# Attention as one stream of tile units, third routing spread in it, small one-hot operations, signed owner ids

### Which function is being tuned?

```python
def attn(x, Qw, Kw, Vw):                      # causal, x: 4 x 512 x 128
    Q, K, V = x @ Qw, x @ Kw, x @ Vw
    s = einsum('bqd,bkd->bqk', Q, K) / sqrt(128) + causal_mask
    return einsum('bqk,bkd->bqd', softmax(s), V)

def ffn(x, router_w, w1, w2):                 # 8 experts, the best 2 for each token
    xf = x.reshape(-1, 128)
    probs = softmax(xf @ router_w.T)
    topv, topi = top_k(probs, 2)
    topv = topv / (topv.sum(-1, keepdims=True) + 1e-9)
    cw = (one_hot(topi, 8) * topv[..., None]).sum(1)
    h = gelu(einsum('td,edh->teh', xf, w1))   # 128 -> 512
    y = einsum('teh,ehd->ted', h, w2)         # 512 -> 128
    return einsum('te,ted->td', cw, y).reshape(x.shape)

x = x + 0.5 * ffn(layernorm(x), router_w, w1, w2)
x = x + attn(layernorm(x), Qw, Kw, Vw)
x = x + 0.5 * ffn(layernorm(x), router_w, w1, w2)
```

### What was edited?

Attention becomes one sequence of 16 units, batch after batch, over five banks, with queries and values of a batch written in turn to one bank. VectorE's maxima, finishes, statistics, joins of the second group's rows and the third routing are put into one hand-written order. ScalarE normalises batches 2 and 3 and copies the values. Each one-hot table is made by 32 operations of one pick and tile each (block table and row table) in place of three or four wide ones. In the last layer a row's owner is a signed id (sign for first or second pick), so that one table gives the row to fetch and the row to write; row 0 of `xn_rows2` is a spare. The third table's matrix products and the fourth routing's logits stand behind the last attention unit; the fourth routing's first part stands ahead of the last layer's blocks, and GpSimd writes two packs of final rows (three blocks) instead of three packs (six blocks) before it goes on to the 30 later fetches.

```diff
+            return bank[u % UNIT_BANKS]
+
+        def unit_of(u):
+
+            return u % HALF, u // HALF
...
+        LAST_RANKS_BESIDE, LAST_ROWS_BESIDE = 2, 8
+        LAST_PIECES = (3, 3, 4, 5, 6, 7, 8, 9)
+        PICK_STEPS = 16
...
+                    pool.iota(signed_row[g][:, k, :], [[sign, GT]], base=sign * (g * GT * P + 1),
+                              channel_multiplier=sign * GT).then_inc(late_consts, 1)
...
-            for n in range(PACKS, sure_end(1) - 1):
+            for n in range(PACKS, sure_end(1) - 2):
                 store_final(n)
             for n in range(sure_end(1), ALL_PACKS):
                 gather_in(n)
-            for n in range(sure_end(1) - 1, ALL_PACKS):
+            for n in range(sure_end(1) - 2, ALL_PACKS):
...
+            def normalise_late(b):
+
+                sc.wait_ge(mean_scaled, b)
+                for t in range(HALF):
+                    n = (b - 2) * HALF + t
+                    nc.scalar.activation(xa[1][:, n, :], xs[:, GT + n, :], ACT.Identity, bias=offset_mean[:, n:n + 1],
+                                         scale=rstd[:, GT + n:GT + n + 1]).then_inc(normed_late, 1)
...
-                wide = [P, TOP * GT, n]
-                yield from following(v.tensor_tensor(in_block[:, :, 0:n], any_block_no[:, first:first + n].unsqueeze(1).to_broadcast(wide),
-                                                     slot_block[:].rearrange("p k t -> p (k t)").unsqueeze(2).to_broadcast(wide),
-                                                     ALU.is_equal))
-                if r >= GROUPS:
-                    v.tensor_tensor(block_rows16[:, :, 1, 0:n], in_block[:, :, 0:n],
-                                    pick_no[:].rearrange("p k t -> p (k t)").unsqueeze(2).to_broadcast(wide), ALU.mult)
-                yield from following(v.tensor_tensor(block_rows16[:, :, 0, 0:n], in_block[:, :, 0:n],
-                                                     token_row[g][:].rearrange("p k t -> p (k t)").unsqueeze(2).to_broadcast(wide),
-                                                     ALU.mult))
-                yield True
+                if r == GROUPS:
+                    dve.wait_ge(late_consts, 2 * GROUPS + 1)
+                owner = (token_row if r < GROUPS else signed_row)[g]
                 for k in range(TOP):
-                    v.tensor_tensor(at_row16[:, k * GT:(k + 1) * GT, :],
-                                    col_no[:].unsqueeze(1).to_broadcast([P, GT, P]),
-                                    slot_row[:, k, :].unsqueeze(2).to_broadcast([P, GT, P]),
-                                    ALU.is_equal).then_inc(one_hots, 1)
-                    yield True
+                    for t in range(GT):
+                        v.tensor_scalar(block_rows16[:, k * GT + t, 0:n], block_no16[:, first:first + n],
+                                        slot_block[:, k, t:t + 1], owner[:, k, t:t + 1], ALU.is_equal, ALU.mult)
+                        in_row = v.tensor_scalar(at_row16[:, k * GT + t, :], col_no16[:], slot_row[:, k, t:t + 1], None,
+                                                 ALU.is_equal)
+                        if t == GT - 1:
+                            in_row.then_inc(one_hots, 1)
+                            yield True
...
-            def route_third():
-                yield from pick(2)
-                yield from scale_shifted(2)
-                yield from place_first(2)
-                yield from slots_of_picks(2)
-                yield from experts_of(PHASE_STARTS[1], SURE_BLOCKS, seg_end[:, 0:E], 2)
-                yield True
-                yield from one_hot(2)
+            def table_third():
                 dve.wait_ge(rows_written, 3)
-                yield from following(v.tensor_copy(row_so_far[:].rearrange("p c n -> p (c n)"), row_ps[:, 0:2 * MAX_BLOCKS]))
-                v.tensor_copy(row_in[1][:, 0:SURE_BLOCKS], row_so_far[:, 0, 0:SURE_BLOCKS]).then_inc(rows_known, 1)
-                yield True
-                yield from final_rows_of(row_so_far[:, 0, 0:SURE_BLOCKS], row_so_far[:, 1, 0:SURE_BLOCKS], 0, SURE_BLOCKS)
+                yield from following(v.tensor_copy(row_so_far[:], row_ps[:, 0:MAX_BLOCKS]))
+                sure = row_so_far[:, 0:SURE_BLOCKS]
+                v.scalar_tensor_tensor(row_in[1][:, 0:SURE_BLOCKS], sure, -1.0, sure, ALU.mult,
+                                       ALU.max).then_inc(rows_known, 1)
+                yield from final_rows_of(row_so_far[:, 0:SURE_BLOCKS], 0, SURE_BLOCKS)
                 yield from leave_for_second()
...
             def route_last():
-                yield from pick(3)
-                yield True
                 yield from place_second(3)
                 yield from slots_of_picks(3)
                 yield from one_hot(3)
+                yield from experts_later(1)
                 dve.wait_ge(rows_written, 4)
-                v.tensor_tensor(row_in[1][:, SURE_BLOCKS:MAX_BLOCKS], row_ps[:, 0:both],
-                                row_so_far[:, 0, SURE_BLOCKS:MAX_BLOCKS], ALU.add).then_inc(rows_known, 1)
-                v.tensor_copy(row_in[1][:, MAX_BLOCKS:SHARED_BLOCKS], row_ps[:, both:LATER_BLOCKS]).then_inc(rows_known, 1)
-                yield True
-                yield from experts_later(1)
-
-            def finals_last():
-                codes = row_ps[:, LATER_BLOCKS:2 * LATER_BLOCKS]
-                v.tensor_tensor(code_known_f[:, 0:both], codes[:, 0:both], row_so_far[:, 1, SURE_BLOCKS:MAX_BLOCKS], ALU.add)
-                v.tensor_copy(code_known_f[:, both:LATER_BLOCKS], codes[:, both:LATER_BLOCKS])
-                v.tensor_tensor(row_known_f[:, 0:both], row_ps[:, 0:both], row_so_far[:, 0, SURE_BLOCKS:MAX_BLOCKS], ALU.add)
-                yield from following(v.tensor_copy(row_known_f[:, both:LATER_BLOCKS], row_ps[:, both:LATER_BLOCKS]))
-                yield from final_rows_of(row_known_f[:], code_known_f[:], SURE_BLOCKS, LATER_BLOCKS)
+                v.tensor_tensor(signed_known[:, 0:both], row_ps[:, 0:both], row_so_far[:, SURE_BLOCKS:MAX_BLOCKS], ALU.add)
+                yield from following(v.tensor_copy(signed_known[:, both:LATER_BLOCKS], row_ps[:, both:LATER_BLOCKS]))
+                v.scalar_tensor_tensor(row_in[1][:, SURE_BLOCKS:SHARED_BLOCKS], signed_known[:], -1.0, signed_known[:],
+                                ALU.mult, ALU.max).then_inc(rows_known, 1)
+                yield True
+                yield from final_rows_of(signed_known[:], SURE_BLOCKS, LATER_BLOCKS)
...
+                b, x = 2 * a, GT * a
+                turn_batch("attend", b)
+                queries(b)
+                score(x)
+                score(x + 1)
+                values(b)
+                score(x + 2)
+                transpose_probs(x)
+                score(x + 3)
+                transpose_probs(x + 1)
+                mix(x)
+                transpose_probs(x + 2)
+                mix(x + 1)
+                turn_batch("attend", b + 1)
+                transpose_probs(x + 3)
+                mix(x + 2)
+                queries(b + 1)
+                if a:
+                    ranks(2)
+                score(x + 4)
+                score(x + 5)
+                values(b + 1)
...
+                mix(x + 6)
+                mix(x + 7)
...
             combine_and_count(0, pair_of(3))
-            rest(rstd_of(HALF, HALF))
-            rest(normalise_half(NORM_OF_ATTEND[0], 1))
-            copy_values(0)
-
-            attend(0, lambda u: combine_and_count(1, pair_of(u // 2 - 2)) if u in (4, 6) else None)
-            for q in range(2, 4):
-                combine_and_count(1, pair_of(q))
-            rest(rstd_of(0, TILES))
-            rest(normalise(NORM_OF_ATTEND[1]))
-            third_route = route_third()
-            for _ in range(3):
-                next_part(third_route)
-            copy_values(1)
-            for _ in range(3):
-                next_part(third_route)
-            attend(1, lambda u: next_part(third_route) if u in THIRD_PIECES else None)
-            rest(third_route)
+            second_norm = chain(rstd_of(HALF, HALF), normalise_batch(1))
+            advance(second_norm, 6)
+            maxima(0)
+            advance(second_norm, 3)
+            maxima(1)
+            rest(second_norm)
+            maxima(2)
+            maxima(3)
+            finish(0)
+            finish(1)
+            count_unit(0)
+            finish(2)
+            count_unit(1)
+            maxima(4)
+            maxima(5)
+            finish(3)
...
+            finish(7)
+            count_unit(6)
+            rest(rstd_of(GT, HALF))
+            rest(scaled_means(0, HALF))
+            count_unit(7)
+            join(1, 4)
+            join(1, 5)
+            third = chain(in_turns(pick(2), rstd_of(0, GT)), scale_shifted(2), place_first(2), slots_of_picks(2),
+                          experts_of(PHASE_STARTS[1], SURE_BLOCKS, seg_end[:, 0:E], 2), one_hot(2))
+            advance(third, 3)
+            maxima(8)
```

(130 more changed lines are left out.)

429 lines of the change are left out of this document (207 added, 222 removed).

### What did one profiled run look like?

One profiled execution on the slowest core, in us unless ns is written; L12 is line 12 of the kernel. 1 busy time (PEld: TensorE's weight loads), 2 busy tenths in 40 slices (PEclk: granted clock), 3 DMA queues, 4 the chain that ended last, 5 costly groups with the idle time before them and its releaser, 6 DMA issues.

```text
span 291.6 us, 5626 instructions
## 1 busy us (share of the span) xinstructions
PE 222.6 (76%) x1839; PEld 205.2 (70%) x1839; DVE 148.8 (51%) x587; ACT 125.2 (43%) x243; POOL 165.8 (57%) x196
## 2 busy tenths in 40 slices
PE   7439899999999986996385769991899999995000
PEld 7438799899899973675153468891889999995000
DVE  5898663314214574789826976785252111215105
ACT  3146527595466411651032257422476655530000
POOL 4446527777547716760710027947777777777730
PEclk9656999999999997998577999998599999999555
DMA  6992213233622321210010001021212241126325
GB/s 191 360 270 105 59 38 89 79 79 102 79 59 74 92 82 36 57 54 0 2 72 1 0 11 54 20 100 38 56 54 54 53 53 55 53 61 212 99 81 171
DMA packets 21787, 23.37 MB, mean 80 GB/s; under 512 B 3240, under 2 KB 16816, under 8 KB 21760
## 3 DMA queue, kind: packets, MB, share of 16 engines
q1 hardware_dynamic: 16832, 12.72, 14.0%
q0 software_dynamic: 4768, 9.77, 13.7%
q10 hardware_dynamic: 160, 0.53, 0.5%
HBM read 14.75 MB, written 8.26 MB: 79 GB/s over the span
## 4 chain that ended last, share of the span: by engine, by line
PE 36%; POOL 22%; issue 19%; DVE 16%; DMA 5%; ACT 1%; POOLq 0%; DVEq 0%; ACTq 0%
PE bank L1213 14%; PE bank L1227 13%; POOL xb L435 10%; POOL final_rows L457 10%; DVE xs L985 3%; PE bank L1201 2%; DMA xb<-xn_rows,row_in 2%; POOL xn L418 2%; DVE at_row L805 2%; PE bank L1166 1%; DVE xT_pack L938 1%; DMA y_rows<-final_rows 1%; PE bank L1149 1%; DVE stats L642 1%; PE bank L1273 1%
## 5 line engine op out<-in xcount | busy, mean ns | idle before, releaser
L435 POOL DMA_INDIRECT xb<-xn_rows,row_in x78 | 74.1, 951 | 60.8 <-issue 48.4
L1213 PE MATMUL bank<-xT_pack,w_block 128*128 128x128 f32 x624 | 84.8, 281 | 5.1 <-DVE xT_pack L938 5.1
L1213 PEld LDWEIGHTS bank<-xT_pack,w_block 128*128 128x128 f32 x624 | 77.4, 196 | 7.5 <-DVE xT_pack L938 7.5
L1227 PE MATMUL bank<-w_sb,act 128*128 x624 | 81.3, 277 | 0.4 <-ACT act L513 0.4
L1227 PEld LDWEIGHTS bank<-w_sb,act 128*128 128x128 f32 x624 | 75.7, 194 | 0.8 <-issue 0.8
L513 ACT ACTIVATE act<-bank 128x512 f32<-128x512 f32 x78 | 46.7, 598 | 62.9 <-PE bank L1213 62.7
L507 ACT COPY w_block<-w_sb 128x512 f32 x78 | 47.1, 614 | 14.3 <-issue 7.5
L457 POOL DMA_INDIRECT final_rows<-y_last,final_row x39 | 38.9, 997 | 14.4 <-issue 11.3
L938 DVE COPY xT_pack<-bank 128x256 f32<-128x256 f32 (+3 forms) x33 | 15.6, 473 | 57.3 <-PE bank L1201 56.8
L446 POOL DMA_INDIRECT y_rows<-slots_out,slot_of x32 | 30.2, 944 | 21.5 <-DMA slots_out<-yb_pack 12.4
L418 POOL TENSOR_SCALAR xn<-xs,moments,rstd 128x128 f32<-128x128 f32 x24 | 19.1, 806 | 17.6 <-DVE rstd L667 17.6
(11 more groups left out here) (169 smaller groups left out, 239.7 us busy)
## 6 DMA issues: line engine op xcount, KB each, us to landing
w_sb<-in_L_ffn_w SPq DMA_DIRECT2D x8, 512.0 KB, 8.2
y_rows<-final_rows SPq DMA_DIRECT2D x8, 256.0 KB, 4.0
xn_rows<-xn SPq DMA_DIRECT2D x3, 512.0 KB, 2.6
xb<-xn_rows,row_in POOLq DMA_INDIRECT x78, 2.6
xs<-in_L_attn_x SPq DMA_DIRECT2D x4, 256.0 KB, 3.7
out<-xs SPq DMA_DIRECT2D x8, 128.0 KB, 1.8
slots_out<-yb_pack SPq DMA_DIRECT2D x7, 128.0 KB
slots_out<-yb_pack SPq DMA_DIRECT2D x4, 192.0 KB
```

The costliest lines, as they stand in the source:

```text
L435: pool.indirect_dma_start(xb[:, b, :], None, tokens, bass.IndirectOffsetOnAxis(ap=row_in[m][:, b:b + 1], axis=0)).then_inc(x_fetched[n], 16)
L1213: mm = nc.tensor.matmul(h_of(c)[:, q * P:(q + 1) * P], w1_block[c % WIDE_BUFS][:, q * P:(q + 1) * P], xT_pack[n % 2][:, j * P:(j + 1) * P] ...
L1227: mm = nc.tensor.matmul(y_ps[n % 2][:, j * D:(j + 1) * D], act[c % WIDE_BUFS][:, q * P:(q + 1) * P], w2_sb[:, bass.ds(at + q * D, D)], sta ...
```

### What were the times without the change?

| | |
|---|---|
| median time | 293.52 us |
| the profiled execution's own time | 293.4 us |
| its span in the profile | 291.6 us |
| busy: TensorE / VectorE / ScalarE / GpSimd | 222.6 / 148.8 / 125.2 / 165.8 us |
| chain of waits, by engine | TensorE 36%, GpSimd 22%, issue 19%, VectorE 16%, DMA 5% |
| GpSimd indirect fetches, both layers | 78, 951 ns each |
| GpSimd indirect writes of final rows | 39, 997 ns each |
| 107.3 to 172.6 us (end of layer one to the last layer's first fetch) | TensorE busy 45.2 us, VectorE 46.6, ScalarE 22.0 |
| 207 to 265 us (of the last layer) | TensorE busy 56.8 us, GpSimd 44.0 |

### What was predicted before the run?

GpSimd's queue of indirect DMAs was taken to bound the last layer, VectorE and latency attention. The terms -2.5 - 2 + 1.5 us, or somewhat better with fewer stalls, led to 289.5 us, range 283 to 296.

### Did it help?

Slower: a run takes 8.4% more time than it did.

The kernel became slower: 319.07 us (median of 4 runs, 316.75 to 319.50) against 293.38 us (4 runs) for the kernel before, a ratio of 1.0844 (95% interval 1.0786 to 1.0902).

What follows compares the result with a forecast made beforehand.

Steps and rivals of the forecast that it cites:

- -2.5 us for attention: Attention's end to the last layer's first fetch: the fetch comes near 170 instead of 172.6, a gain of 2 to 3 us.
- +1.5 for the one-hots: Start of the first layer: 32 small operations take 5 to 6 us where the old set took 3.5, about 1.5 later.
- fewer stalls: End of the sum: the total could come out somewhat better if the attention stream stalls less; no size given.
- 49 us of VectorE work and 5 us of stalls: Attention from the first maximum, near 111.5 us: this work and these stalls put the last unit's end near 166.
- The last layer's term: Last layer: with the fourth routing ahead of the blocks, GpSimd's idle time shrinks by some 2 us.
- GpSimd's queue sets the end: Last layer: indirect DMAs at 1.25 us each without a gap; the end moves with the first fetch, plus at most 3.3 us.
- The third table behind the last unit: After attention: the third table's products, now behind the last turns and logits, add another 4 to 5 us before the first fetch.
- The first maximum: Start of attention: without the wait for both batches it comes some 7.5 us earlier, near 111.5 us instead of 119.0.
- The way to the other side that was named: Stalls at each batch's start, attention ending near 171, first fetch at 176, one-hots costing 2 us: 298 us; slower had 0.25.

### Why was the prediction wrong?

The kernel was forecast faster, at 289.5 us, and took 319.07. (The forecast's three terms, -2.5 us for attention, -2 for the last layer and +1.5 for the one-hots, come to 290.5; the last 1 us stood on fewer stalls, and there were more.) Two causes make most of the loss, each shown by a run. The small one-hot operations: with the wide ones put back alone the kernel took 306.35 us, 12.7 less. And the place of the third routing in VectorE's order: with it taken earlier, and nothing else changed, the kernel took 311.28 us, 7.8 less. With both it took 301.86, a ratio of 1.0194 to the kernel before instead of 1.0844.

What failed:

- **Attention was not 49 us of VectorE work and 5 us of stalls.** This is the step with the largest error. From VectorE's first maximum to its finish of the last attention unit it took 68.3 us, and the last unit ended at 187.8 us, not near 166. VectorE was busy for 45.0 us of it, so the work was not priced too low: the 5 us of stalls were 23.3, waits and short gaps together. The kernel before already had 13.8 (42.1 us busy of 55.9). A sum of VectorE's operations with a little for stalls does not see what stands behind a wait. The finish of unit 10 ended 7.5 us after that of unit 9, because TensorE had batch 3's transposes in front of unit 10's product, and those waited for VectorE's reciprocal root and ScalarE. VectorE stood for 3.9 us before that finish, while the rest of the third routing's choice of experts (its picks) lay behind it in the order. Batch 3's scores stood behind the ranks (TensorE's counts of the picks), and the ranks behind the picks. The slots and the one-hots were then made one after another at the end, from 174 to 187.4 us. Taking the same routing earlier, with the same 45 us of VectorE work, took 6.5 us out of the time from the first maximum to the last layer's first fetch.
- **The one-hots were priced right and counted once.** The prediction held that 32 small operations take 5 to 6 us where the wide set takes 3.5; they took 5.9. But it charged 1.5 us, at the start of the first layer alone, where the difference was 2.4. There are four tables, and in the changed order all of them were waited for: with the wide ones put back, the first fetch came 2.4 us sooner after the table's start, the tenth another 3.9, attention was 2.8 shorter and the last layer's tenth fetch came 2.5 sooner after its first. In that last place TensorE had finished the layer's second pack by 209.5 us, but VectorE copied it at 216.5, behind its one-hots (to 214.1 us) and the expert numbers of the later blocks (another 2.3 us); GpSimd stood for 7.3 us before its second final write. With the small operations and the signed ids put into the old order the loss was 8 us (303.57 us, ratio 1.0271).
- **TensorE's clock was left out.** Its granted clock was 0.59 to 0.74 between 140.6 and 171.1 us, so that for more than half of that time it stood at the lower of its two levels (1.2 GHz, half of 2.4), with TensorE waiting between short pieces of work. With idle products put at these waits it was 0.83 to 1.00, and the kernel took 313.33 us, 5.7 less. The Trainium skill says (TensorE: Matmul & The Clock Gate, "What's actually happening") that the throttled state is the default and that activity releases it; this trace agrees, as the clock rose with nothing but idle products added. This gain cannot be added to the two others: taking the routing earlier raised the mean granted clock from the first maximum to the last unit as well, from 0.80 to 0.86.
- **The last layer's term had the wrong sign.** 2 us were to come from less idle time of GpSimd. From the first to the tenth fetch it took 28.5 us, as before, though three writes of 1.25 us fewer stood there, as GpSimd's longest wait there grew from 2.8 to 7.3 us. The three writes were put behind the late fetches, where the queue has no gap to speak of, and the tenth fetch to the last write took 82.9 us instead of 78.6. With wide one-hots the first part does gain (26.0 us), but the second part gives it back (83.5).

What held: GpSimd's queue sets the end, so that the end followed the first fetch of the last layer. That moved 19.1 us, the queue's end 23.3; from the tenth fetch to the last write the queue's steps came 1.27 us apart on average, as before. TensorE is close behind it: the chain that ended last runs through its products from 222.8 to 286.5 us. The third table behind the last unit was put at 4 to 5 us and took 3.9. The first maximum does come sooner after layer one: 73.6 us after the tenth fetch instead of 77.9, 4.4 us where 7.5 were forecast. But layer one itself was late by that much, for its one-hots, so the first maximum stood at 119.5 us, where VectorE's timeline before has 118.9.

The way to the other side that was named (stalls at each batch's start, one-hots) has causes of the right kind, at 298 us; it took both at a fraction of their size, and the place of the routing is not in it.

Still open: the 1.9% that the kernel with wide one-hots and the earlier routing is slower than before (1.35% with batch 3's normalisation taken earlier as well, its interval overlapping the other). Its stage times put it on attention (58.5 us where it was 55.9), on the third table behind the last unit and on the three late writes; none of these was undone by itself.

### What carries over to other kernels?

Before a wide operation is split into many small ones, measure what one small one costs from start to start, and multiply by every place that uses it: here 0.36 us a pair, 16 pairs, four tables. When the work of several chains is put into one order by hand on in-order engines, don't add up busy time: for each wait, ask what stands behind it, and put work that waits for nothing ahead of it. And a queue without a gap gives back nothing: three writes moved from before it to its end came with 4.3 us more there.

### What did the runs show of the hardware?

- On VectorE a row operation of 128 f16 columns with one per-partition scalar starts 0.16 us before its successor, a block operation of 23 or 30 columns with two scalars 0.20 us before its own. Two wide row operations of 1,024 f32 columns take 2.36 us, the sixteen small ones with 16-bit data that replace them 16 x 0.16 = 2.6 us: the split gains nothing even there, and the block operations come on top. The Trainium skill says (VectorE: DVE Perf Modes, "The TRN2 errata") that operations with SBUF sources pay a fixed cost per instruction, which weighs most on small ones; this trace agrees in so far as the price does not follow the columns.
- TensorE's clock has a price in other engines' time: in the changed kernel the queries' products of batch 2 took 2.09 us at a granted clock of 0.50 and those of batch 0 took 1.14 at 1.00. VectorE waited 3.57 us for the first maximum behind the former; ScalarE's copies and the first scores lie in that wait as well.
